# Bias part on VectorE, the query scale in the row maximum, two heads in 128 rows for the output projection

**Profiler page.** The page is one execution under the profiler, slowest core; times in us unless marked ns, Lnnn a source line. Parts: engine busy times, 40 slices in busy tenths (PEclk is TensorE's granted clock), DMA queues, the critical chain, the costliest instruction groups (busy, mean ns, idle before and its releaser), DMA issues.

```text
span 227.1 us, 4090 instructions; the slowest of 8 cores (223.5 to 227.1 us)
## 1 busy us (share of the span) xinstructions
PE 212.8 (94%) x1249; PEld 180.9 (80%) x1249; DVE 183.0 (81%) x385; ACT 171.4 (75%) x359; POOL 171.2 (75%) x227
## 2 busy tenths in 40 slices
PE   7897989997999999799999999899999999999993
PEld 6585768877787898689897898789887898788893
DVE  1886799949886989959895979869895988898973
ACT  2585999756995799757986889858986889689621
POOL 6468597488885999799986999799977999645400
PEclk9999999999999999999999999999999999999999
DMA  4387065859528384775739282845547192870301
GB/s 132 104 175 174 2 134 123 167 93 240 130 67 175 130 161 122 162 116 114 191 86 202 85 187 93 163 119 132 145 114 190 46 197 84 176 197 0 95 0 46
DMA packets 17261, 28.78 MB, mean 127 GB/s; under 512 B 2296, under 2 KB 7128, under 8 KB 17240
## 3 DMA queue, kind: packets, MB, share of 16 engines
q1 hardware_dynamic: 14688, 24.44, 48.7%
q10 hardware_dynamic: 2552, 4.10, 5.9%
HBM read 14.05 MB, written 0.31 MB: 63 GB/s over the span
## 4 chain that ended last, share of the span: by engine, by line
PE 37%; POOL 16%; ACT 13%; DMA 13%; issue 8%; DVE 7%; SPq 3%; ACTq 1%; DVEq 0%; POOLq 0%
PE ps L976 6%; PE ps L1019 6%; PE ps L989 5%; DMA r_bc<-recip_rows 5%; PE ps L930 5%; PE ps L932 4%; PE ps L931 4%; DMA k_c<-k_hi 4%; ACT prb L609 4%; SPq L349 3%; ACT h_st L585 3%; ACT pT_hi L620 3%; DVE prb L767 2%; POOL k_lo L501 2%; ACT hid_hi L591 2%
## 5 line engine op out<-in xcount | busy, mean ns | idle before, releaser
L767 DVE CUSTOM_DVE_ANT_0 prb<-ps,mask 128x1024 f32<-128x1024 f32 (+1 forms) x64 | 52.2, 816 | 20.2 <-PE ps L976 19.8
L620 ACT ACTIVATE pT_hi<-ps 128x256 fp32r<-128x256 f32 (+1 forms) x96 | 47.6, 515 | 21.7 <-PE ps L989 21.6
L609 ACT ACTIVATE prb<-prb,nmax 128x1024 f32<-128x1024 f32 (+1 forms) x64 | 53.1, 830 | 12.1 <-DVE nmax L767 10.6
L778 DVE TENSOR_TENSOR pT_lo<-ps,pT_hi 128x256 fp32r<-128x256 f32 (+1 forms) x96 | 54.1, 592 | 6.0 <-ACT pT_hi L620 5.0
L989 PE MATMUL ps<-ident,prb 128*128 128x128 f32 x320 | 47.7, 273 | 1.2 <-DVE vv L759 1.1
L989 PEld LDWEIGHTS ps<-ident,prb 128*128 128x128 f32 x320 | 38.1, 141 | 7.5 <-DVE vv L759 1.6
L1019 PE MATMUL ps<-pT_hi,vv 128*128 128x512 f32 (+7 forms) x128 | 37.7, 314 | 0.6 <-DVE g_bc L793 0.6
L1019 PE MATMUL ps<-pT_lo,vv 128*128 128x512 f32 (+7 forms) x128 | 35.5, 314 | 0.0
L976 PE MATMUL ps<-k_hi,q_zd 128*128 128x256 f32 (+1 forms) x96 | 29.9, 366 | 1.3 <-issue 0.8
L753 DVE SCALAR_TENSOR_TENSOR hid_lo<-h_st,rb,hid_hi 128x512 fp32r<-128x512 f32 x32 | 29.2, 919 | 0.0
L976 PE MATMUL ps<-k_c,q_zd 128*128 128x256 f32 (+1 forms) x96 | 29.0, 356 | 0.0
(11 more groups left out here) (142 smaller groups left out, 469.6 us busy)
## 6 DMA issues: line engine op xcount, KB each, us to landing
w_raw<-w SPq DMA_DIRECT2D x16, 256.0 KB, 4.5
q_zd<-q_hi SPq DMA_DIRECT2D x15, 256.0 KB, 3.2
k_c<-k_lo SPq DMA_DIRECT2D x15, 256.0 KB, 3.9
k_c<-k_hi SPq DMA_DIRECT2D x15, 256.0 KB, 4.5
r_bc<-recip_rows ACTq DMA_DIRECT2D x15, 256.0 KB, 3.3
g_bc<-gate_rows SPq DMA_DIRECT2D x9, 256.0 KB, 5.8
q_zd<-q_lo SPq DMA_DIRECT2D x16, 128.0 KB, 3.2
wqk_raw<-w_qk SPq DMA_DIRECT2D x8, 128.0 KB, 5.2
```

The source lines that it names most:

```text
L609: nc.scalar.activation(v, v, ACT.Exp, bias=nmax[:, m], scale=-1.0, accum_out=rsum[:, head % 4, slot:slot + 1]).then_inc(exp_done, 1)
L620: nc.scalar.activation(pT_view(pT_hi[head % 2], unit, c), chunk_view(unit, c), ACT.Copy).then_inc(t_hi, 1)
L767: nc.vector.tensor_tensor_reduce(prb[slot_of(unit)][:, :], score_view(unit), mask[:, NK - n:NK], 1.0, MASKED, ALU.add, ALU.min, nmax[:, m] ...
L778: nc.vector.tensor_tensor(pT_view(pT_lo[head % 2], unit, c), chunk_view(unit, c), pT_view(pT_hi[head % 2], unit, c).bitcast(F32), ALU.subt ...
```

**Starting point.**

| | before |
|---|---|
| time, median of 3 runs | 229.03 us (229.02 to 231.6) |
| profiled execution, its own time | 228.92 us |
| its span on the slowest core | 227.1 us (cores from 223.5 to 227.1) |
| PE busy | 212.8 us, 94% |
| DVE busy | 183.0 us, 81% |
| ACT busy | 171.4 us, 75% |
| POOL busy | 171.2 us, 75% |
| DVE busy in the 150 us from 45 to 195 | 124.0 us |
| POOL busy in the 150 us from 45 to 195 | 129.3 us |

**Reference program.**

```python
# attention, 16 heads of 64
q, k, v = (xn @ w).reshape(bs, n, h, hd)      # for w_q, w_k, w_v
q, k = q * scale, k * scale                   # scale = 1 / sqrt(64)
dot = where(causal, einsum('bqhd,bkhd->bhqk', q, k), -inf)
out = einsum('bhqk,bkhd->bqhd', softmax(dot), v).reshape(bs, n, h * hd)
attention = out @ w_u + b_u
# ffn, 8 experts of 512 hidden units, the 2 best of a softmax router
# (its own layer norm, with gamma and beta, goes ahead of it)
full = relu(xn @ W1[e] + b1[e]) @ W2[e] + b2[e]
c = einsum('ef,efh->eh', relu(b1), W2) + b2   # the bias part
c_total = c.sum(axis=0)
ffn = residual + sum(scores * (full[idx] - c[idx] + c_total))
```

**Patch.**

- The bias part of an expert is computed by VectorE, in four operations on 128 x 128 that multiply and add in one, in unit 6 of a round (unit 2 of the last), in place of GpSimd's four multiplications and one addition of 512 columns.
- GpSimd no longer multiplies the query weights by the scale. The operation that takes the row maximum multiplies the scores by it; the mask and the starting value of the minimum change sign.
- GpSimd adds the low values' share of each head to its high one, puts the two heads of a pair into 128 rows, and splits those once. The output projection of a pair is three products of 512 columns in place of four, and its weights are loaded once, not twice. The last pair, which is projected from unsplit data, gets its doubled weights in a buffer of their own (`wu_last`), loaded in round 1.

```diff
@@ -316,8 +314,8 @@
 
             def load_wu(pair):
                 if pair:
-                    sp.wait_ge(wu_lo_done, wu_split(pair - 1))
-                sp.dma_start(wu_raw[:, :, :], w_u[pair]).then_inc(ld_wu, 16)
+                    sp.wait_ge(wu_lo_done, pair)
+                sp.dma_start(wu_raw[:, :], w_u[pair]).then_inc(ld_wu, 16)
 
             def load_w1(e):
                 if e:
...
@@ -327,7 +325,7 @@
             def load_w2(e):
                 if e:
                     sp.wait_ge(w2_lo_done, e)
-                    sp.wait_ge(c_added, e)
+                    sp.wait_ge(c_added, FB * e)
                 sp.dma_start(w2_raw[:, :], w_2[e]).then_inc(ld_w2, 16)
 
             def load_gates(e):
...
@@ -379,8 +377,10 @@
                     load_w2(it)
                 if nxt:
                     spread(it + 1, 0)
-                if it:
+                if it and nxt:
                     load_wu(it)
+                if it == 1:
+                    sp.dma_start(wu_last[:, :, :], w_last).then_inc(ld_last, 16)
                 if nxt:
                     load_w1(it + 1)
                 if it % 2 and it // 2 + 2 < GROUPS:
...
@@ -421,9 +421,6 @@
 
             def split_wqk(pair):
                 pool.wait_ge(ld_wqk, 16 * (pair + 1))
-                nc.gpsimd.tensor_scalar(wqk_raw[:, 0, :], wqk_raw[:, 0, :], QK_SCALE, 1.0, ALU.mult, ALU.mult
-                                        ).then_inc(wqk_scaled, 1)
-                pool.wait_ge(wqk_scaled, pair + 1)
                 if pair:
                     pool.wait_ge(qk_ready, 3 * pair)
                 nc.gpsimd.tensor_scalar(wqk_hi[:, :, :], wqk_raw[:, :, :], 1.0, 1.0, ALU.mult, ALU.mult
...
@@ -446,14 +443,10 @@
                 pool.wait_ge(ld_wu, 16 * (pair + 1))
                 if pair:
                     pool.wait_ge(out_ready, pair)
-                nc.gpsimd.tensor_scalar(wu_1[:, :, :], wu_raw[:, :, :], 1.0, 1.0, ALU.mult, ALU.mult).then_inc(wu_hi_done, 1)
+                nc.gpsimd.tensor_scalar(wu_hi[:, :], wu_raw[:, :], 1.0, 1.0, ALU.mult, ALU.mult).then_inc(wu_hi_done, 1)
                 pool.wait_ge(wu_hi_done, pair + 1)
-                rows = slice(HD, P)
-                nc.gpsimd.tensor_scalar(wu_2[0:HD, :, :], wu_raw[0:HD, :, :], 1.0, 1.0, ALU.mult, ALU.mult
+                nc.gpsimd.tensor_tensor(wu_lo[:, :], wu_raw[:, :], wu_hi[:, :].bitcast(F32), ALU.subtract
                                         ).then_inc(wu_lo_done, 1)
-                nc.gpsimd.tensor_tensor(wu_2[rows, :, :], wu_raw[rows, :, :], wu_1[rows, :, :].bitcast(F32), ALU.subtract
-                                        ).then_inc(wu_lo_done, 1)
-                pool.wait_ge(wu_lo_done, wu_split(pair))
 
             def split_w1(e):
                 pool.wait_ge(ld_w1, 16 * (e + 1))
...
@@ -472,18 +465,6 @@
                 pool.wait_ge(w2_hi_done, e + 1)
                 nc.gpsimd.tensor_tensor(w2_lo[:, :], w2_raw[:, :], w2_hi[:, :].bitcast(F32), ALU.subtract
                                         ).then_inc(w2_lo_done, 1)
-
-            def add_bias_part(e):
-
-                pool.wait_ge(w2_lo_done, e + 1)
-                for f in range(FB):
-                    c = w2_raw[:, P * f:P * (f + 1)]
-                    nc.gpsimd.tensor_scalar(c, c, rb1[:, FB * e + f:FB * e + f + 1], 1.0, ALU.mult, ALU.mult).then_inc(c_scaled, 1)
-                pool.wait_ge(c_scaled, FB * (e + 1))
-                if e:
-                    pool.wait_ge(c_added, e)
-                v = csum[:, :, :].rearrange("p f h -> p (f h)")
-                nc.gpsimd.tensor_tensor(v, v, w2_raw[:, :], ALU.add).then_inc(c_added, 1)
 
             def split_qk(n):
 
...
@@ -500,16 +481,28 @@
                 pool.wait_ge(qk_hi, n + 1)
                 nc.gpsimd.tensor_tensor(lo, src, hi.bitcast(F32), ALU.subtract).then_inc(qk_lo, 1)
 
-            def split_head(head):
+            def sum_head(head):
+
                 pool.wait_ge(o_norm, head + 1)
                 if head >= 2:
-                    pool.wait_ge(out_ready, head // 2)
-                nc.gpsimd.tensor_scalar(o_1[:, head % 2, :], o_n[:, :], 1.0, 1.0, ALU.mult, ALU.mult).then_inc(o_hi, 1)
-                pool.wait_ge(o_hi, head + 1)
-                nc.gpsimd.tensor_scalar(o_2[HD:P, head % 2, :], o_n[0:HD, :], 1.0, 1.0, ALU.mult, ALU.mult).then_inc(o_dup, 1)
-                pool.wait_ge(o_dup, head + 1)
-                nc.gpsimd.tensor_tensor(o_2[0:HD, head % 2, :], o_n[0:HD, :], o_1[0:HD, head % 2, :].bitcast(F32), ALU.subtract
-                                        ).then_inc(o_lo, 1)
+                    pool.wait_ge(op_lo_done, head // 2)
+                if head % 2:
+                    pool.wait_ge(w2_lo_done, head // 2 + 2)
+                else:
+                    pool.wait_ge(w1_lo_done, head // 2 + 2)
+                h = slice(HD * (head % 2), HD * (head % 2 + 1))
+                nc.gpsimd.tensor_scalar(o_low[:, :], o_n[HD:P, :], 1.0, 1.0, ALU.mult, ALU.mult).then_inc(o_moved, 1)
+                pool.wait_ge(o_moved, head + 1)
+                nc.gpsimd.tensor_tensor(o_pair[h, :], o_n[0:HD, :], o_low[:, :], ALU.add).then_inc(o_sum, 1)
+                pool.wait_ge(o_sum, head + 1)
+
+            def split_pair(pair):
+                pool.wait_ge(o_sum, 2 * (pair + 1))
+                if pair:
+                    pool.wait_ge(out_ready, pair)
+                nc.gpsimd.tensor_scalar(op_hi[:, :], o_pair[:, :], 1.0, 1.0, ALU.mult, ALU.mult).then_inc(op_hi_done, 1)
+                pool.wait_ge(op_hi_done, pair + 1)
+                nc.gpsimd.tensor_tensor(op_lo[:, :], o_pair[:, :], op_hi[:, :].bitcast(F32), ALU.subtract).then_inc(op_lo_done, 1)
 
             for h in range(2):
                 nc.gpsimd.memset(q_zd[h][:, 0, :].bitcast(F32), 0.0).then_inc(made, 1)
...
@@ -542,13 +535,13 @@
                     split_qk(5)
                 split_w2(it)
                 if it:
-                    split_head(2 * it - 1)
-                add_bias_part(it)
+                    sum_head(2 * it - 1)
+                    split_pair(it - 1)
                 if it + 2 < PAIRS:
                     split_wqk(it + 2)
                 if nxt:
                     split_w1(it + 1)
-                    split_head(2 * it)
+                    sum_head(2 * it)
                 if it + 2 < PAIRS:
                     for k in range(3):
                         split_qk(3 * (it + 2) + k)
...
@@ -764,7 +757,7 @@
                 if unit >= QB:
                     dve.wait_ge(t_ready, chunk_no(unit - QB + 1))
                 n, m = 2 * P * (slot_of(unit) + 1), slice(unit % 8, unit % 8 + 1)
-                nc.vector.tensor_tensor_reduce(prb[slot_of(unit)][:, :], score_view(unit), mask[:, NK - n:NK], 1.0, MASKED,
+                nc.vector.tensor_tensor_reduce(prb[slot_of(unit)][:, :], score_view(unit), mask[:, NK - n:NK], QK_SCALE, -MASKED,
                                                ALU.add, ALU.min, nmax[:, m]).then_inc(max_done, 1)
 
             def head_recip(head):
...
@@ -782,7 +775,7 @@
                 dve.wait_ge(o_ready, head + 1)
                 dve.wait_ge(ld_r, 16 * (head + 1))
                 if head:
-                    dve.wait_ge(o_lo, head)
+                    dve.wait_ge(o_sum, head)
                 nc.vector.tensor_tensor(o_n[:, :], ps[:, head_bank(head), :], r_bc[:, :], ALU.mult).then_inc(o_norm, 1)
 
             def add_expert(e):
...
@@ -793,6 +786,18 @@
                 nc.vector.tensor_tensor(gated, ps[:, O_BANK, :], gated, ALU.mult).then_inc(y_gated, 1)
                 dve.wait_ge(y_gated, e + 1)
                 nc.vector.tensor_tensor(acc[:, :], acc[:, :], gated, ALU.add).then_inc(acc_step, 1)
+
+            def add_bias_part(e):
+                dve.wait_ge(ld_w2, 16 * (e + 1))
+                if e:
+                    dve.wait_ge(c_added, FB * e)
+                else:
+                    dve.wait_ge(made, MADE)
+                    dve.wait_ge(rb_done, 1)
+                for f in range(FB):
+                    nc.vector.scalar_tensor_tensor(out=csum[:, f, :], in0=w2_raw[:, P * f:P * (f + 1)],
+                                                   scalar=rb1[:, FB * e + f:FB * e + f + 1], in1=csum[:, f, :],
+                                                   op0=ALU.mult, op1=ALU.add).then_inc(c_added, 1)
 
             def add_out(pair):
                 dve.wait_ge(out_ready, pair + 1)
...
@@ -896,6 +901,8 @@
                             hidden_lo(n)
                     if u == (6 if it < PAIRS - 1 else 3) and it:
                         add_out(it - 1)
+                    if u == (6 if it < PAIRS - 1 else 2):
+                        add_bias_part(it)
                     if u == 5:
                         head_norm(2 * it)
                     for kind, n in aux_jobs(it, u):
...
@@ -1021,18 +1028,15 @@
                 mm.then_inc(o_ready, 1)
 
             def project_out(pair):
-                pe.wait_ge(wu_lo_done, wu_split(pair))
```

(49 more changed lines are left out.)

**Forecast.** The prediction took TensorE to set the pace in the steady stretch, with GpSimd second. Its terms: 229.0 - 1.6 (product) - 2.3 (waits) + 0.7 (VectorE delay) = 225.8 us, range 223.0 to 229.0 us.

**Effect.** The edit cost 0.86% of the run time.

| | before | after |
|---|---|---|
| time, median of 21 runs | 231.38 us (228.83 to 233.82) | 231.91 us (230.71 to 233.16) |
| ratio, 95% interval | | 1.0086 (1.0059 to 1.0114) |
| profiled execution, its own time | 228.92 us | 232.07 us |
| spans, mean of the 8 cores | 225.2 us | 228.2 us |
| PE, DVE, ACT, POOL busy on the slowest core, us | 212.8, 183.0, 171.4, 171.2 | 213.5, 199.1, 170.8, 140.7 |

The change made the kernel 0.9% slower. The ratio leaves out runs in which one die ran at a lower clock, and the median of before holds some of them. GpSimd lost 30.5 us of work and VectorE gained 16.1 us.

A forecast was written before the change was run, and what follows sets the result against it.

The forecast's parts named there:

- One product of TensorE less in seven pairs: Output projections on TensorE: one 512-column product fewer in each of seven pairs saves 7 x 0.23 = 1.6 us, all on the path.
- GpSimd's round about 3.8 us shorter, and the 2.3 us of waits for it gone: GpSimd without bias part (1.82 + 1.30 us) and scaling (0.69 us) each round; TensorE's 2.3 us of waits in two places go.
- What else GpSimd is relieved of "is slack": GpSimd's relief beyond the 2.3 us of waits brings nothing more, as TensorE has little idle time left to give back.
- Packing the heads balanced on GpSimd: Two 1.28 us subtractions become additions, plus one 128-row subtraction, against two fewer full copies and a smaller output-weight split: balanced.
- VectorE's new bias operations 8 us in all, 0.7 us of delay: Four 128 x 128 operations in each of eight rounds, at least 0.23 us each, about 8 us; VectorE some 82% busy, delay 0.7 us.
- The other side that was named: Row maxima and low halves behind VectorE's bias operations: all 8 us come through, 235.4 us; slower by over 2% had chance 0.06.

**Why the prediction was wrong.**

The forecast was 225.8 us from 229.0, 1.4% faster; measured was 0.9% slower, and the time lay outside the range. The main cause: the work taken off GpSimd made its split of the next expert's first weights run about 2.3 us earlier relative to VectorE, onto the third of the four low halves that VectorE takes of a round's hidden units. Both engines read SBUF there: the low half ends 0.54 to 0.55 us behind GpSimd's subtraction when it starts during it (69 places), and it took 1.43 us on average in place of 0.89. VectorE's row maximum, ScalarE's exponent and the staging of a projection follow it in order, and TensorE waits for them. With GpSimd's split cut to 8 columns, so that nothing lay beside that low half, the ratio to the kernel before was 1.0006 (0.9972 to 1.0040) in place of 1.0086 (1.0059 to 1.0114), and one of the middle rounds (2 to 5) took 24.86 us in place of 25.51. With the split moved later instead, in kernels without the bias part, the ratio fell from 1.0107 to 1.0023, with intervals that overlap, and a middle round from 25.53 to 24.89 us. Both ratios fall by 0.8% of the time, about 1.9 us.

Step by step, as the prediction had it:

- One product of TensorE less in seven pairs, 1.6 us, all on the path: wrong. TensorE ran back to back over long stretches, but right behind the output projection stands a wait for a PSUM bank. With a fourth product put back, a middle round took 25.53 us against 25.51. The projection stands in unit 6 of a round's eight. With four products and the bias part alone moved, units 5 and 6 together took 9.17 us where the third low half was short; with three products and the split cut short they took 9.23. In the middle rounds the saved product only made the wait longer.
- GpSimd's round about 3.8 us shorter, and the 2.3 us of waits for it gone: right. That wait fell to 0.5 us, and unit 5 of a middle round, which holds it, from 4.09 to 3.57 us. With the split cut short, 0.40 us of this reaches the end of a middle round (24.86 us against 25.26 before), 1.6 us in the four of them.
- What else GpSimd is relieved of "is slack", a term of nothing: this is the step that failed most. Slack of GpSimd let it run ahead, and what it did earlier stood beside something else. In the middle rounds that cost 0.65 us each (25.51 against 24.86 us), more than the 0.40 us that the shorter wait gave. No row of GpSimd or TensorE alone shows it; one has to ask what each engine does at the time when the relieved engine now works.
- Packing the heads balanced on GpSimd: right in the sum, as GpSimd lost 30.5 us in eight rounds, 3.8 us in each, which is the bias part and the scaling alone, and wrong in the place that matters. Ahead of the split of the query and key weights it put four operations (0.62, 1.29, 0.62, 1.28 us) where there were three (0.62, 0.61, 1.28). With the bias part put back on GpSimd, unit 5 of a middle round took 4.68 us, longer than before the change.
- VectorE's new bias operations 8 us in all, 0.7 us of delay: the operations were mis-sized. They took 14.0 us (32 times 437 ns), as one of 128 x 128 takes 0.34 us alone, not a quarter of the 919 ns that one of 512 columns took on average, and the fourth one of the last round 1.44 us on average over the cores. The delay came out near the forecast, but for no reason that it gave: behind round 5 the kernels with them took 0.6 us more than those without (51.3 against 50.7 us, and 51.0 against 50.4), all of it in the last round. In rounds 2 to 5 they cost next to nothing: with the split cut short VectorE kept them all and a round was 24.86 us, against 24.89 us with the later split and no bias part.
- In the last round they did cost. The four stand in unit 2 there, with GpSimd packing beside them, and TensorE waits for the packed pair (timeline of core 4 of after):

```profile
207.55 3.61 DVE L798 SCALAR_TENSOR_TENSOR csum<-w_raw,rb,csum 128x128 f32<-128x128 f32 x4
211.08 0.94 DVE L760 CUSTOM_DVE_ANT_0 prb<-ps,mask 128x768 f32<-128x768 f32 x1
```

```profile
207.49 1.28 POOL L496 TENSOR_TENSOR o_pair<-o_n,o_low 64x512 f32<-64x512 f32 x1
208.91 0.74 POOL L503 TENSOR_SCALAR op_hi<-o_pair 128x512 fp32r<-128x512 f32 x1
209.74 1.27 POOL L505 TENSOR_TENSOR op_lo<-o_pair,op_hi 128x512 fp32r<-128x512 f32 x1
```

The output projection started at 211.11 us, right behind the end of the last of these, and by the distance of its starts TensorE had stood still for 1.42 us. Unit 3 of the last round, which holds that projection, took 3.25 us before, 3.92 with the bias part left out and 4.47 after. Rounds 6 and 7 with the finish took 1.6 us more after than before, of which 1.0 is there without any bias part: 0.7 of it is that same unit, which now waits for the packing. With the bias part left out the projection still started 0.10 us behind the end of GpSimd's last operation for it (210.48 and 210.38 us on core 4); before the change it followed TensorE's previous product after 0.24 us. This is the second part of the loss; what the other 0.3 us are stays open.

The sum over the mean span of the two profiled executions: +0.5 us until the end of round 1, +1.0 us in the four middle rounds, +1.6 us behind them, about 3 us in all; the ratio of 1.0086 stands for 2 us. The first term stays open. The end of round 1 goes with the time at which VectorE can gate the first expert (over the 8 cores their correlation is 0.97, before and after). That started at 49.2 us before and at 50.1 us after, it moved by up to 1.8 us between the kernels, and no run isolates it.

The other side that was named, VectorE's added work coming through in full (235.4 us), was not the mechanism either, though the sign was: with the bias part left out altogether the kernel was still 1.1% slower.

**What to carry to other kernels.**

Before taking work off an engine that only waits are counted on, list what it will do earlier, and what the engine that it shares a path to SBUF with does at that time. Work that an engine does in order, even work that nobody waits for, also holds its later work back and so apart from that of others. And a saving is worth nothing ahead of a wait for something another engine provides: look at what the next instruction waits for, not at how busy the stretch is. In tightly coupled rounds, the length of each unit averaged over rounds and cores shows both at once.

**What was not expected of the hardware.**

- A VectorE pass with two SBUF tensors (128 x 512) took 0.74 us alone and up to 1.88 us beside GpSimd's 1.30 us subtraction; one of 128 x 128 took 0.34 us alone, and the four of one round 4.15 us in the kernel with the split moved later. VectorE's subtraction from PSUM (128 x 512) took 683 ns before and after.
- It goes both ways. GpSimd's copy of 128 x 256 took 0.41 us before (138.33 us in the trace of core 4), beside a row maximum, and 0.84 us after (137.63 us), beside a low half that had started first, at 137.02 us, and took 1.18 us. The section "Who interferes with whom" of "SBUF — State Buffer" in the Trainium skill says that issue order decides who blocks; this pair of rows agrees.
- The stretch is the same each time in these traces: whether the low half started with GpSimd's subtraction or up to 1.0 us behind it, it ended 0.54 to 0.55 us after it, and alone it takes 0.74 us. The section "Summary: rules for kernel authors" of the same page in the Trainium skill says that with two SBUF inputs, against a GpSimd operation that reads SBUF, the second one to issue is blocked until the first has finished; these rows agree, if the first 0.19 us of the pass need no read of the second tensor, which is an estimate from the two lengths (0.74 - 0.55) and not shown.
